# Splitting the negated row maxima on GpSimd, with one bf16 turn and a ScalarE copy, and quantising the weights in 14 pieces

### What does this kernel compute?

```python
# attention: x [8, 1024, 256], 16 heads of 16, float32
xn = (x - mu) / sqrt(var + 1e-6) * ln_g + ln_b
q, k, v = split(xn @ w_qkv.T + b_qkv)
scores = where(causal, q @ k.T * 0.25, -inf)
probs = softmax(scores / 0.1) * clip(sigmoid(xn @ w_ent.T + b_ent), 0.1, 2.0)   # gate by key
x = layernorm(x + ((probs @ v) @ w_out.T + b_out) * 0.1)
# feed-forward: every linear quantises both operands to fp4 in blocks of 16 along the last axis
def fp4_quant_dequant(x):
    scale = maximum(max(abs(block)) / 6, 1e-12)
    return GRID[searchsorted(MID, abs(block / scale))] * sign(block) * scale
h = silu(q(x) @ q(w_gate).T) * (q(x) @ q(w_up).T)
x = layernorm(x + q(h) @ q(w_down).T)
```

### What was edited?

Before, VectorE wrote the negated maxima, TensorE turned them in float32, and VectorE split the turned tile from PSUM in four steps. Now VectorE's negation wakes GpSimd, which splits the tile of 128 partitions and 32 columns in five chained operations; one matmul of the 96 columns of bf16 parts against the identity turns them, and ScalarE copies the 96x128 result out after its second exponential of step 8. The second part of the change quantises 320 columns in every second group, where 160 were quantised in every group.

```diff
-WSTEPS = NG * (B - 1)
+WSTEPS = NG // 2 * (B - 1)
...
-            return None if isinstance(b, int) else b * NG + (k - 1)
+            return None if isinstance(b, int) or k % 2 else b * (NG // 2) + (k // 2 - 1)
...
-                    pe.transpose(MISC[0:GH * KT, 0:P], mneg[:], ident[:]).then_inc(mT_ps, 1)
+                    pe.matmul(MISC[0:MROWS * GH * KT, 0:P], mparts[:].rearrange("p r c -> p (r c)"), identb[:],
+                              start=True, stop=True).then_inc(mT_ps, 1)
...
+                def take_maxima(b, k):
+                    act.wait_ge(mT_ps, groups(b, k, 1, 2))
+                    if not first(b, k):
+                        act.wait_ge(m_in[(k - 1) % NG], rounds(b, k - 1, 16 * MROWS))
+                    act.activation(mT[:], MISC[0:MROWS * GH * KT, 0:P], ACT.Copy).then_inc(mT_ready, 1)
...
+                            if left and (s, j) == (NSTEP - EARLY + 1, 1):
+                                take_maxima(b, k + 1)
...
+                def split_maxima(b, k):
+                    ch = Chain(pool, split_step, groups(b, k, 4))
+                    wait_apart(pool, neg_ready, groups(b, k, 1, 1), fence)
+                    wait_apart(pool, mT_ps, groups(b, k, 1, 1), fence)
+                    ch.link(pool.tensor_copy(mparts[:, 0], mneg[:]), fence)
+                    ch.link(pool.tensor_tensor(mrest[:, 0], mneg[:], mparts[:, 0], ALU.subtract), fence)
+                    ch.link(pool.tensor_copy(mparts[:, 1], mrest[:, 0]), fence)
+                    ch.link(pool.tensor_tensor(mrest[:, 1], mrest[:, 0], mparts[:, 1], ALU.subtract), fence)
+                    pool.tensor_copy(mparts[:, 2], mrest[:, 1]).then_inc(mneg_ready, 1)
...
                 def group(b, k, left):
+                    weights(b, k)
+                    if left:
+                        split_maxima(b, k + 1)
...
-                    dve.tensor_scalar(mv[:, :, half:], mtop[:], -1.0, None, ALU.mult).then_inc(mneg_ready, 1)
-
-                def split(b, k, turn):
-                    src = MISC[0:GH * KT, 0:P]
-                    if turn == 0:
-                        dve.wait_ge(mT_ps, groups(b, k, 1, 2))
-                        dve.tensor_copy(mT[:, 0, :], src).then_inc(split_step, 1)
-                        return
-                    dve.wait_ge(split_step, groups(b, k, 3, turn))
-                    if turn == 1:
-                        dve.tensor_tensor(mrest[:], src, mT[:, 0, :], ALU.subtract).then_inc(split_step, 1)
-                    elif turn == 2:
-                        dve.tensor_copy(mT[:, 1, :], mrest[:]).then_inc(split_step, 1)
-                    else:
-                        dve.tensor_tensor(mT[:, 2, :], mrest[:], mT[:, 1, :], ALU.subtract).then_inc(mT_ready, 1)
+                    dve.tensor_scalar(mv[:, :, half:], mtop[:], -1.0, None, ALU.mult).then_inc(neg_ready, 1)
...
-                            if left and 0 <= GH * (s - (NSTEP - EARLY + 1)) + j - 2 < 4:
-                                split(b, k + 1, GH * (s - (NSTEP - EARLY + 1)) + j - 2)
```

More of the change, by code:

```diff
@@ L561, in attention @@
         mneg = sb("mneg", [P, GH * KT])
-        mrest = sb("mrest", [GH * KT, P])
-        mT = sb("mT", [GH * KT, MROWS, P], BF16)
+        mrest = sb("mrest", [P, 2, GH * KT])
+        mparts = sb("mparts", [P, MROWS, GH * KT], BF16)
+        mT = sb("mT", [MROWS * GH * KT, P], BF16)
         oT = sb("oT", [P, 2, QUAD])
@@ L584, in attention @@
         neg_step = sem("neg_step")
+        neg_ready = sem("neg_ready")
         split_step = sem("split_step")
@@ L660, in maxima @@
                         sp.dma_start(qp[g][ROWS + r:ROWS + r + 1].rearrange("o j (t q) -> o (j t) q", q=P),
-                                     mT[:, r, :]).then_inc(m_in[g], 16)
+                                     mT[r * GH * KT:(r + 1) * GH * KT, :]).then_inc(m_in[g], 16)
                 load_values(0, 0)
@@ L809, in _ @@
                 act.sem_inc(o_ready, 1)
+                take_maxima(0, 0)
                 run(act, group)
@@ L814, in _ @@
             def _(pool):
+                fence = sem("pool_fence2")
+                def split_maxima(b, k):
[7 more added lines that the diff above has]
+                    pool.tensor_copy(mparts[:, 2], mrest[:, 1]).then_inc(mneg_ready, 1)
                 for g in range(NG):
@@ L822, in _, with weights @@
                 pool.wait_ge(padded, 2)
+                split_maxima(0, 0)
                 pool.wait_ge(wraw_in, 16 * W_DMAS)
                 pool.sem_inc(wq_ready, 1)
-                fence = sem("pool_fence2")
                 def group(b, k, left):
+                    weights(b, k)
+                    if left:
+                        split_maxima(b, k + 1)
+                def weights(b, k):
                     n = part(b, k)
@@ L867, in negate @@
                     dve.wait_ge(piece_max, pieces_before(b, k + 1, BANKS))
-                    dve.wait_ge(mT_ps, groups(b, k, 1, 1))
+                    dve.wait_ge(mneg_ready, groups(b, k, 1))
                     mv = mneg[:].rearrange("p (j t) -> p j t", j=GH)
@@ L873, in negate @@
                     ch.link(dve.tensor_scalar(mv[:, :, 0:half], mxc[:, g % 2, :, 0:half], -1.0, None, ALU.mult))
-                    dve.tensor_scalar(mv[:, :, half:], mtop[:], -1.0, None, ALU.mult).then_inc(mneg_ready, 1)
-                def split(b, k, turn):
-                    src = MISC[0:GH * KT, 0:P]
-                    if turn == 0:
-                        dve.wait_ge(mT_ps, groups(b, k, 1, 2))
-                        if not first(b, k):
-                            dve.wait_ge(m_in[(k - 1) % NG], rounds(b, k - 1, 16 * MROWS))
-                        dve.tensor_copy(mT[:, 0, :], src).then_inc(split_step, 1)
-                        return
-                    dve.wait_ge(split_step, groups(b, k, 3, turn))
-                    if turn == 1:
-                        dve.tensor_tensor(mrest[:], src, mT[:, 0, :], ALU.subtract).then_inc(split_step, 1)
-                    elif turn == 2:
-                        dve.tensor_copy(mT[:, 1, :], mrest[:]).then_inc(split_step, 1)
-                    else:
-                        dve.tensor_tensor(mT[:, 2, :], mrest[:], mT[:, 1, :], ALU.subtract).then_inc(mT_ready, 1)
+                    dve.tensor_scalar(mv[:, :, half:], mtop[:], -1.0, None, ALU.mult).then_inc(neg_ready, 1)
                 def finish(b, k, qc, turn):
@@ L960, in _ @@
                 negate(0, 0)
-                for turn in range(4):
-                    split(0, 0, turn)
                 for i in range(EARLY * GH):
```

### What did one profiled run look like?

One profiled execution on the slowest core, in us unless ns is written; L12 is line 12 of the kernel. 1 busy time (PEld: TensorE's weight loads), 2 busy tenths in 40 slices (PEclk: granted clock), 3 DMA queues, 4 the chain that ended last, 5 costly groups with the idle time before them and its releaser, 6 DMA issues. The chain is left out here.

```text
span 2003.4 us, 40944 instructions
## 1 busy us (share of the span) xinstructions
PE 1866.4 (93%) x10820; PEld 996.3 (50%) x10820; DVE 1572.9 (79%) x4744; ACT 1047.1 (52%) x2217; POOL 534.6 (27%) x553
## 2 busy tenths in 40 slices
PE   7888779999999999999999999967999999999997
PEld 4455414444444434344344344335777777777765
DVE  7767568887978878788788788527888888888875
ACT  3444406676766667666666667743433433343331
POOL 5666520000000000000000000023555465555543
PEclk9989959999999999999999999989999999999998
DMA  5977792343443525253444432010010001001000
GB/s 166 256 196 206 213 199 44 61 71 64 68 70 62 86 46 86 46 86 61 71 65 66 70 62 44 2 40 11 11 43 21 21 21 42 21 21 42 10 11 32
DMA packets 129326, 140.98 MB, mean 70 GB/s; under 512 B 15840, under 2 KB 99936, under 8 KB 129120
## 3 DMA queue, kind: packets, MB, share of 16 engines
q1 hardware_dynamic: 129120, 138.53, 32.8%
HBM read 87.37 MB, written 50.33 MB: 69 GB/s over the span
## 5 line engine op out<-in xcount | busy, mean ns | idle before, releaser
L797 ACT ACTIVATE pt<-st 128x512 f32<-128x512 f32 (+3 forms) x1536 | 661.5, 494 | 380.9 <-PE st L722 296.4
L852 DVE CUSTOM_DVE_ANT_0 masked<-mx,future 128x384 bf16<-128x384 f32 (+3 forms) x1024 | 467.3, 486 | 113.5 <-PE mx L696 110.4
L719 PE MATMUL st<-qp,kp 99*128 99x512 bf16 (+3 forms) x1536 | 506.3, 336 | 29.2 <-issue 22.9
L696 PE MATMUL mx<-kp,qp 96*128 96x512 bf16 (+3 forms) x1536 | 517.6, 342 | 15.9 <-DVEq L956 9.2
L857 DVE TENSOR_REDUCE mxc<-mx 128x1 f32<-128x512 f32 x512 | 318.5, 682 | 61.1 <-PE mx L696 52.5
L737 PE MATMUL oo<-pt,vg 128*32 128x512 f32 (+3 forms) x3072 | 329.3, 501 | 0.2
L719 PEld LDWEIGHTS st<-qp,kp 99*128 99x128 bf16 x1536 | 150.8, 98 | 283.6 <-ACT pt L797 200.0
L696 PEld LDWEIGHTS mx<-kp,qp 96*128 96x128 bf16 x1536 | 152.3, 99 | 207.4 <-DVE mxc L852 62.8
L722 PE MATMUL st<-identb,future 128*128 128x128 bf16 x1024 | 222.9, 224 | 0.0
L833 POOL TENSOR_TENSOR wy<-wraw,winv 128x160 f32<-128x160 f32 x28 | 12.8, 458 | 743.4 <-DVE winv L923 743.4
L1222 PE MATMUL psum<-wdT,hT 128*128 128x256 f32 (+1 forms) x768 | 190.7, 390 | 0.0
(11 more groups left out here) (119 smaller groups left out, 2228.3 us busy)
## 6 DMA issues: line engine op xcount, KB each, us to landing
qk_parts<-parts SPq DMA_DIRECT2D x128, 192.0 KB, 3.0
qp<-qk_parts SPq DMA_DIRECT2D x192, 128.0 KB, 4.1
kp<-qk_parts SPq DMA_DIRECT2D x192, 128.0 KB, 6.6
v_padded<-vp SPq DMA_DIRECT2D x64, 256.0 KB, 4.0
vg<-v_padded SPq DMA_DIRECT2D x32, 512.0 KB, 8.8
xin<-in_x SPq DMA_DIRECT2D x16, 512.0 KB, 4.3
xres<-in_x SPq DMA_DIRECT2D x16, 512.0 KB, 4.2
out<-x SPq DMA_DIRECT2D x16, 512.0 KB, 3.2
```

The source lines that it names most:

```text
L696: pe.matmul(MX[i % BANKS][:, 0:w], qp[g][0:ROWS, j, qt * P:(qt + 1) * P], kp[g][0:ROWS, j, k0:k0 + w], start=True, stop=True).then_inc(pie ...
L719: mm = pe.matmul(bank[:, 0:w], kp[g][0:ROWS + MROWS, j, kt * P:(kt + 1) * P], qp[g][0:ROWS + MROWS, j, q0:q0 + w], start=True, stop=not diag)
L797: act.activation(pt[:, s % RING, j, 0:w], ST[i % BANKS][:, 0:w], ACT.Exp, scale=EXP_SCALE).then_inc(exp_done, 1)
L852: red = dve.tensor_tensor_reduce(out=masked[:, i % BANKS, 0:w], in0=src, in1=future[:, QUAD - w:], scale=1.0, scalar=MASKED, op0=ALU.add, ...
```

### What were the times without the change?

| what | value |
|---|---|
| median of 3 runs | 2004.91 us (2002.25 to 2006.08) |
| the profiled execution, span | 2003.4 us |
| TensorE / VectorE / ScalarE / GpSimd busy, whole span | 93% / 79% / 52% / 27% |
| 900 to 1200 us: TensorE, VectorE, ScalarE, GpSimd busy | 292.15, 252.52, 200.72, 8.26 us of 300 |
| granted TensorE clock, 900 to 1200 us | 0.98 |
| VectorE's four split operations (each 32x128), a group | 0.269, 0.269, 0.210, 0.275 us |
| VectorE's six weight operations, a piece of 160 columns | 0.276, 0.163, 0.211, 0.168, 0.321, 0.321 us |
| VectorE's normalisation of half a group (reciprocal, product) | 0.253, 0.420 us |

### What happened to the run time?

The kernel needs nearly the same time, 0.40% more.

The changed kernel takes 2011.0 us (2009.23 to 2013.99, 10 runs); the kernel before took 2005.07 us in the same comparison (1999.57 to 2008.5, 10 runs). The ratio is 1.0040, with a 95% interval of 1.0026 to 1.0054: slower by 0.4%, where faster was forecast.

A forecast was written before the change was run, and what follows sets the result against it. TensorE was taken to bound attention, waiting 82.4 us over 25 groups for VectorE to give back banks. A 16 us gain against an 8 us loss gave -8 us or so: 1996 us, range 1980 to 2012, chance of faster 0.58.

The forecast's parts named there:

- the gain of 16 us: VectorE's freed time in attention: about 0.55 us less on TensorE in each of some 30 groups, 16 us.
- the loss of 8 us: Step 8: TensorE stands some 0.6 us for GpSimd's chain, gets about half back; 0.25 us a group, 8 us.
- The wait: Turn in step 8: GpSimd's five operations need about 1.9 us against 1.27 us of slack; TensorE stands some 0.6 us.
- the weights: Half as many, doubled weight pieces: about 0.5 us less VectorE work per group, giving TensorE back 0.35 us.
- the splits: Steps 8 and 9: four operations, 1.02 us, leave VectorE, giving TensorE back 0.2 us a group.
- VectorE's pile-up: VectorE work was said to count where it piles up, in step 3 and steps 6 to 9.
- only in words: The parts of the maxima reach the queue earlier than from a split begun at 645.13; no size given.
- ScalarE's copy: The extra copy of the turned parts, about 0.3 us, was said to fall in ScalarE's idle time.

### Why was the prediction wrong?

The prediction added up a gain of 0.55 us a group from VectorE's freed time and a loss of 0.25 us from TensorE's wait for GpSimd, and forecast 1996 us; the kernel took 2011.0 us against 2005.07. The range of 1980 to 2012 held the time, but the sign was wrong. In the terms of its sum, the gain of 16 us came to nothing, and the loss of 8 us was 13.8 us.

- **The main cause of the slowdown is the turn's wait for GpSimd.** TensorE turns the negated maxima at a fixed place, after the first head of step 8. In the changed kernel the input for this comes 2.14 us after VectorE's negation, when 1.27 us would have been in time. TensorE starts the turn 0.87 us later in the step, and the step grows from 3.55 to 4.04 us in each of the 28 groups of the loop: 13.8 us. With the turn and the copy moved two heads later and nothing else changed, the step was 3.55 us again and the ratio to the kernel before fell from 1.0040 to 0.9999. With two more links in the chain, the step was 4.85 us, longer by the whole delay.
- **The wait was seen but sized too small.** The prediction said that the chain needs 1.9 us, that TensorE stands 0.6 us and gets half back: 0.25 us a group. The operations were sized well (0.211 us a cast, 0.245 us a subtraction, forecast 0.2 to 0.25). The missing part lies between them: 0.17 to 0.18 us before each dependent one, and 0.27 us from VectorE's last negation to the first. TensorE did get 0.38 us back in step 8, since VectorE had emptied the banks by then (its waits for VectorE in that step fell from 0.85 us a group to none); 0.87 less 0.38 is the 0.49 us that stays.
- **The step that failed most is the gain: "I expect the weights to give back 0.35 us and the splits 0.2 us on TensorE".** The weights are the feed-forward weights, quantised in half as many pieces of twice the width; the splits are VectorE's four operations that made three bf16 parts of the turned maxima. Neither gave back anything that these runs can show. With the turn moved, so that its wait is gone, and VectorE still without the splits and with half as many weight pieces, TensorE waited 84.3 us for VectorE between 400 and 1200 us, against 82.4 us before the change. Steps 9 to 11 are as long with four splits as with none there, and a kernel before without three of the four kept the length of steps 8 to 11 and waited for VectorE as long as before (81.2 us). The prediction placed VectorE's pile-up in step 3 and in steps 6 to 9. In the trace of the kernel before TensorE waits for VectorE 0.85 us a group in step 8, with the normalisation and the negation just ahead of it, 1.38 us in steps 4 and 5 together, 0.35 us each in steps 6 and 7, and not at all in steps 3 and 9. VectorE stood 0.22 us for TensorE's next chunk in step 10 and 0.56 us in step 11, so it had caught up after the splits without them costing TensorE anything.
- **The halved number of pieces is neutral because a longer piece costs more.** In three of four groups a piece of 160 columns cost steps 4 and 5 little (2.42 and 2.35 us, against 2.42 and 2.26 with none). A piece of 320 made the same steps 2.56 and 2.39 us in one group and 2.91 and 2.39 in another. Steps 3 to 5 summed to 202.0 us before and 202.1 after, and undoing this part alone left the kernel at 1.0029 of the kernel before, inside the interval of the changed one. That the three banks take up most of a short piece is an inference, not tested.
- **Two gains were not in the sum, or only in words.** The parts of the maxima reach the DMA queue earlier, and the first step of every fourth group, which had waited for them, fell from 3.10 us on average to 2.65 us: 3.1 us. The two steps after the loop's return were 3.9 us shorter, with the clock for less time at its lower level (27 us over the six returns, against 41 us before).
- **ScalarE's copy cost nothing that can be seen, as forecast.** It takes 0.263 us and stays in step 8 in the kernel with the turn moved, where that step is as short as before. Nor did GpSimd's new work slow VectorE: the masked row maxima over 512 columns, which read their mask from SBUF and run beside the chain, take 0.687 us before and after. The Trainium skill, Perfetto Trace Analysis, section Optimizing Scalar/DVE Operations, warns that moving work from VectorE to GpSimd may not help, as the two share a read port to SBUF. The trace agrees that the move did not help, but not for this reason: VectorE's operations kept their length, and it was latency that cost.
- **The turn as a plain matmul cost nothing either.** It takes 0.257 us, where the float32 transpose took 0.273. The Trainium skill, Perfetto Trace Analysis, section Transposes, says that a transpose should be used and not a standard matmul; with 96 bf16 columns in place of 32 of float32 this case shows no loss from the matmul, but doesn't compare the two on the same tile.

### What carries over to other kernels?

Before work leaves a busy engine, look at the steps it would leave: if that engine has idle time in them, or the bottleneck does not wait for it there, the move is worth nothing, however large the total of waits is. A chain of small dependent operations moved to another engine is a matter of latency, not of throughput: add up the gaps between its links and move its consumer by as much, for a consumer that waits holds up what stands behind it: here TensorE stood empty for 0.7 us at the turn, with the next head's matmuls behind it. Moving the turn two heads later gave back what the change had cost (0.9999 of the kernel before), and no more. And when a wait gets shorter, ask whether a new wait has only taken its place: the waits for VectorE fell from 82.4 to 62.8 us in the slower kernel, and rose to 84.3 us in the one where the turn no longer waited.

### What did the runs show of the hardware?

**A dependent link on GpSimd costs nearly as much between operations as in them.** The operations take 0.21 and 0.245 us, and 0.17 to 0.18 us pass between them. In the loop, where each wait compares with a value from a register and adds an increment of another semaphore, the links start 0.39 to 0.42 us apart (645.40, 645.79, 646.21 above). In the last batch, outside the loop, the waits are on constants and the same operations start 0.29 to 0.31 us apart. The timeline of the changed kernel there:

```profile
1289.62 0.17 DVE L905 TENSOR_SCALAR mneg<-mtop 128x16 f32<-128x16 f32 x1
...
1289.86 0.21 POOL L836 CAST mparts<-mneg 128x32 bf16<-128x32 f32 x1 [27.57 <-DVE mneg L905]
1290.15 0.25 POOL L837 TENSOR_TENSOR mrest<-mneg,mparts 128x32 f32<-128x32 f32 x1
1290.46 0.21 POOL L838 CAST mparts<-mrest 128x32 bf16<-128x32 f32 x1
1290.75 0.24 POOL L839 TENSOR_TENSOR mrest<-mrest,mparts 128x32 f32<-128x32 f32 x1
1291.06 0.21 POOL L840 CAST mparts<-mrest 128x32 bf16<-128x32 f32 x1
...
1291.62 0.22 PE L706 MATMUL misc<-identb,mparts 128*96 128x128 bf16 x1
```

The chain ends 1.48 us after the negation, the turn doesn't wait for it, and step 8 there is 3.31 us, against 3.25 us in the kernel before. So the same change costs 0.06 us outside the loop and 0.49 us in it. Whether the register, the added increment or something else of the loop makes the difference was not tested apart.

**A wait can cost more than its length, through TensorE's clock.** With two links more, TensorE stood 1.5 to 1.8 us for the turn, and in nine of 28 groups the granted clock then fell from 1.00 to 0.50 (from 2.4 to 1.2 GHz). These groups hold 15 us more, beside the 22.6 us of the longer chain itself. They are the seven with the longest waits (1.61 to 1.81 us) and two of the 21 that stood 1.51 to 1.53 us; the seven are also the third of the loop's four groups each time, so what decides isn't shown. The 0.71 us of the changed kernel did not do this in any group. Where the loop returns, TensorE stands for 2.9 to 3.65 us in all these kernels, and the lower clock follows. Stretches after one such return in the kernel before, then one in the changed kernel:

```profile
584.00:586.00 2.00, 0.00 (x0) 0.00 (x0) 0.00 (x0) 0.00 (x0) 0.00 (x0) 1.00 0.07 16
587.00:590.00 3.00, 3.00 (x10) 1.34 (x11) 1.38 (x2) 1.54 (x3) 0.00 (x0) 0.50 0.04 8
590.00:593.00 3.00, 3.00 (x19) 1.16 (x17) 1.74 (x3) 1.68 (x4) 0.00 (x0) 0.50 0.10 11
```

```profile
590.00:592.00 2.00, 0.00 (x0) 0.00 (x0) 0.00 (x0) 0.00 (x0) 0.00 (x0) 1.00 0.03 8
594.00:597.00 3.00, 3.00 (x18) 1.30 (x17) 1.83 (x4) 1.68 (x4) 0.00 (x0) 0.50 0.03 8
598.00:601.00 3.00, 3.00 (x29) 1.24 (x28) 2.37 (x14) 1.69 (x6) 0.00 (x0) 1.00 1.08 142
```

The lower clock lasted about twice as long at this return in the kernel before; over six returns the clock was at its lower level for 41 us before, 27 us after, and 41 us with the turn moved, and the two steps behind them took 64.1, 60.2 and 64.7 us. Each is from one profiled execution, and whether the change itself shortens these stretches or they fall so by chance was not settled.
